# Four cross-attention layers on one core: the first chunk's values in two column halves, and another order of the first loads

### What does this kernel compute?

```python
# one layer, cut
q = heads(x @ Wq)                       # 112 x 320 per batch
for segment in segments(layer):         # text: tokens 0..76; image: the rest; some small groups of 4 tokens
    k = heads(ctx[segment] @ Wk[segment])
    v = heads(ctx[segment] @ Wv[segment])
    out += merge(softmax(q @ k.T / 4) @ v)
x = out @ Wo + bias + x
```

### What was edited?

In layers 0 and 2 the piece `VT` is gone. The first chunk's value piece now runs, for each of the four context slices, one matmul of tokens 0 to 63 with the text weights into partitions 0 to 63 and one of tokens 64 to 127 with the image weights into partitions 64 to 127, at two column positions of the array. ScalarE copies rows 0 to 63 to the text values, and all rows, those of text zeroed, to the image values. Text tokens 64 to 76, the 13 left over, are made for all eight batches together by one piece per layer (`VL`, 104 rows), and a transfer per unit puts a batch's 13 rows in place.

At the start, the second small group's key weights go to ScalarE's queue and the first's ahead of the query weights on the sync queue; their value weights go to the end of the sync queue's first loads; the second context follows the first layer's value weights. The rest of `x`, and the left-over tokens, are loaded on the sync queue behind the first unit's packing transfers. Loads for later groups and layer 1 get later places, and the plan's assumed load times are new.

```diff
 PIECES = [
-    [("K", 0), ("K", 1), ("K", 2), ("VT", 0), ("V", 0), ("V", 1), ("V", 2)],
     [("K", 0), ("K", 1), ("K", 2), ("V", 0), ("V", 1), ("V", 2)],
-    [("K", 0), ("K", 1), ("K", 2), ("VT", 0), ("V", 0), ("V", 1), ("V", 2)],
+    [("K", 0), ("K", 1), ("K", 2), ("V", 0), ("V", 1), ("V", 2)],
+    [("K", 0), ("K", 1), ("K", 2), ("V", 0), ("V", 1), ("V", 2)],
...
+    if s in (0, 2 * B - 1):
+        steps.append((0.05 if s == 0 else 0.70, "VL", s and 2, 0))
...
-ISSUED = {"SP": 14.0, "ACT": 7.0}
-LOADED = {"SP": 17.0, "ACT": 21.0}
-LANDED = {"kip": 7.5, "k": 10.0, "q": 12.0, "v": 19.0, "vip": 21.0, "context": 17.0, "small_k": 17.0, "x": 6.0}
+ISSUED = {"SP": 16.0, "ACT": 8.5}
+LOADED = {"SP": 24.0, "ACT": 22.0}
+LANDED = {"kip": 9.4, "k": 11.0, "q": 16.0, "v": 17.0, "vip": 20.0, "context": 23.0, "small_k": 14.5, "small_v": 24.5}
...
-            for kind, us, after in (("rows", 1.3, ("DVE", "segments", 0, 0)), ("const", 4.0, None), ("WO", 1.3, None)):
-                add("SP", kind, 0, 0, us, 30.0, [packs[-1], packed, after], "later", 2.0)
-            add("ACT", "x", 0, 0, 2.6, 30.0, [("ACT", "q2", 0, 1), ("ACT", "Sv", 0, 0)], lag=6.0)
+            for kind, us, at, moves in (("left", 2.6, 30.0, 4.0), ("rows", 1.3, 30.0, 1.0), ("x", 2.6, 30.0, 3.5),
+                                        ("const", 4.0, slots[1] + 12.0, 2.0), ("WO", 1.3, slots[1] + 20.0, 1.5)):
+                add("SP", kind, 0, 0, us, at, [packs[-1], packed, ("DVE", "segments", 0, 0) if kind == "rows" else None],
+                    "later", moves=moves)
...
-            load_q(0)
             sp.dma_start(CS[:, :, :, :],
                          ins["ctx_small"].rearrange("(k p) g n -> p k g n", p=128)).then_inc(tokens_in, 16)
-            for n in ("S0_k", "S1_k"):
-                load_w(n, WS[n], small_in[0])
+            load_w("S0_k", WS["S0_k"], small_in[0])
+            load_q(0)
             sp.dma_start(IDN[:, :], ins["ident"]).then_inc(ident_in, 16)
             sp.dma_start(IPM[:, :], ins["image_rows"]).then_inc(marks_in, 16)
+            for n in ("S0_v", "S1_v"):
+                load_w(n, WS[n], small_v0_in)
...
+            def load_left():
+                for k in range(NCK):
+                    sp.dma_start(CL[:, k, :, :], ins["ctx0"][:, 128 * k:128 * k + 128, TXT - LEFT:TXT]
+                                 .rearrange("b p t -> p b t")).then_inc(left_in, 16)
...
+            def place_left(u):
+
+                sp.wait_ge(vl_copied, layer(u) // 2 + 1)
+                if u > 2:
+                    sp.wait_ge(pv_done, len(BURSTS) * (u - 2))
+                b = batch(u)
+                sp.dma_start(VT[u % 3][TXT - LEFT:TXT, :, 0:D],
+                             TL[LEFT * b:LEFT * b + LEFT, :].rearrange("p (h c) -> p h c", h=H)).then_inc(vl_in[u % 3], 16)
...
+            def text_left(l):
...
+                for k in range(NCK):
+                    last = mm(MI[0:B * LEFT, 0:C], CL[:, k, :, :].rearrange("p b n -> p (b n)"), W[l]["v"][:, k, :],
+                              start=(k == 0), stop=(k == NCK - 1))
+                last.then_inc(vl_ready, 1)
...
-                elif kind == "VT":
+                elif kind == "V" and two and i == 0:
                     for k in chunks:
-                        last = mm(dst[0:TXT, 0:C], ct[:, k, 0:TXT], W[l]["v"][:, k, :],
-                                  start=(k == 0), stop=(k == NCK - 1))
+                        for p0, name in ((0, "v"), (64, "vip")):
+                            last = mm(dst[p0:p0 + 64, 0:C], ct[:, k, p0:p0 + 64], W[l][name][:, k, :],
+                                      start=(k == 0), stop=(k == NCK - 1), tile_position=(0, p0))
...
+                    if ns == 2:
+                        pe.wait_ge(vl_in[u % 3], 16 * left_nth(u))
...
             load_ctx(0)
             load_x(0, 2, x_first)
-            load_ctx(1)
+            load_v("S1_k", WS["S1_k"], small_in[0])
             load_v("L0_v", WA["v"], w0_in["v"])
             load_v("L0_vip", WA["vip"], w0_in["vip"])
+            load_ctx(1)
...
-                if kind == "VT":
-                    copy(VT[u % 3][0:TXT, :, 0:D],
-                         src[0:TXT, 0:C].rearrange("p (h c) -> p h c", h=H)).then_inc(v_ready, 1)
-                    return
+                if i == 0 and two_segments(u):
+                    copy(VT[u % 3][0:64, :, 0:D], src[0:64, 0:C].rearrange("p (h c) -> p h c", h=H))
...
-                elif kind == "Sv":
-                    load_v("S0_v", WS["S0_v"], small_v0_in)
-                    load_v("S1_v", WS["S1_v"], small_v0_in)
-                elif kind == "x":
-                    load_x(2, B, x_rest)
```

More of the change, by code:

```diff
@@ L30 @@
 HALF = 188
+LEFT = TXT - 64
 LAYERS = 4
@@ L91, in piece_base, with two_segments, left_nth @@
     return sum(len(PIECES[layer(v)]) for v in range(u))
-def v_base(u):
-    return sum(1 for v in range(u) for kind, _ in PIECES[layer(v)] if kind in ("V", "VT"))
+def two_segments(u):
+    return len(SEGS[layer(u)]) == 2
+def left_nth(u):
+    return sum(1 for v in range(u + 1) if two_segments(v) and v % 3 == u % 3)
 def small_nth(u):
@@ L312, in unit_front @@
                           moves=3.2)
-        if u == 0:
-            add("ACT", "Sv", 0, 0, 1.3, 18.0, [("ACT", "q", 0, 5)], moves=4.5)
         weights = past("SP", "W", l) if batch(u) == 0 else None
@@ L325, in unit_front @@
                 if u == 0:
-                    plan.begin[last] = LANDED[{"VT": "v", "V": "vip"}.get(kind, "k" if part == 2 or i == 2 else "kip")]
+                    plan.begin[last] = LANDED["vip" if kind == "V" else "k" if part == 2 or i == 2 else "kip"]
                 elif u == 1:
@@ L348, in unit_front @@
             else:
-                copied = follow("ACT", "v" if kind == "V" else "vt", u, p, 0.5, [last, past("PE", "pv", u - 3, GROUPS - 1)], "v")
+                both = i == 0 and two_segments(u)
+                copied = follow("ACT", "v", u, p, 1.0 if both else 0.5, [last, past("PE", "pv", u - 3, GROUPS - 1)], "v")
                 plan.leaves[copied] = first
+        if two_segments(u):
+            if batch(u) == 0:
+                text = pe("VL", l, 0, passes(C, NCK), [weights])
+                if u == 0:
+                    plan.steps[text][4].append(("SP", "left", 0, 0))
+                plan.takes[text] = "misc"
+                copied = follow("ACT", "VL", l, 0, 0.5, [text])
+                plan.leaves[copied] = text
+            follow("SP", "vl", u, 0, 0.63, [("ACT", "VL", l, 0), past("PE", "pv", u - 3, GROUPS - 1)], then=4.0, moves=0.4)
         pair = u // 2
@@ L358, in unit_front @@
             elif u == 2:
-                plan.steps[q][4].append(("ACT", "x", 0, 0))
+                plan.steps[q][4].append(("SP", "x", 0, 0))
             one = follow("ACT", "q1", pair, part, [0.5, 0.41][part], [q, past("SP", "q", u - 1, len(QPARTS) - 1)])
@@ L368, in unit_front @@
             keys = past("SP", "k", u - 1, (piece_at(u - 1, 2), len(KPARTS) - 1)) if u % 2 else None
-            packed = follow("SP" if u else "ACT", "q", u, r, 1.25, [made, free, keys], then=0.0 if u else 8.0, moves=0.5)
+            packed = follow("SP" if u else "ACT", "q", u, r, 1.25, [made, free, keys], then=0.0 if u else 16.0, moves=0.5)
         if u == 0:
-            for kind, us, after in (("rows", 1.3, ("DVE", "segments", 0, 0)), ("const", 4.0, None), ("WO", 1.3, None)):
-                add("SP", kind, 0, 0, us, 30.0, [packs[-1], packed, after], "later", 2.0)
-            add("ACT", "x", 0, 0, 2.6, 30.0, [("ACT", "q2", 0, 1), ("ACT", "Sv", 0, 0)], lag=6.0)
+            for kind, us, at, moves in (("left", 2.6, 30.0, 4.0), ("rows", 1.3, 30.0, 1.0), ("x", 2.6, 30.0, 3.5),
+                                        ("const", 4.0, slots[1] + 12.0, 2.0), ("WO", 1.3, slots[1] + 20.0, 1.5)):
+                add("SP", kind, 0, 0, us, at, [packs[-1], packed, ("DVE", "segments", 0, 0) if kind == "rows" else None],
+                    "later", moves=moves)
         for n in range(TWOS):
@@ L420, in unit_back @@
                          [past_small("POOL", "w", u), past("SP", "small", [0, 1, 1, 2][l]) if batch(u) == 0 else None,
-                          ("SP", "const", 0, 0)], moves=0.7)
-            ready = follow("POOL", "w", u, 0, 0.9 * small_groups(u), [loaded, past_small("PE", "T", u)], then=6.0)
+                          ("PE", "s", u, TWOS - 1) if u < 2 else None], moves=0.7)
+            ready = follow("POOL", "w", u, 0, 0.9 * small_groups(u), [loaded, past_small("PE", "T", u), ("SP", "const", 0, 0)], then=6.0)
         values = [("ACT", "v", u, p) for p, (kind, _) in enumerate(PIECES[l]) if kind == "V"][-1]
@@ L440, in unit_back @@
             pv = pe("pv", u, g, len(burst) * (0.57 + 0.19 * (len(SEGS[l]) - 1)) + 0.19 * (l == 3 and g > 0),
-                    [e, values, ("POOL", "one", u, 0), before, norms, ("DVE", "G", u, len(PIECES[3]) - 1) if l == 3 else None])
```

(87 more changed lines are left out.)

### What does the profiler show before the change?

How to read it: one execution, slowest core, us unless ns; L and a number is a source line. 1 busy time by engine, 2 the same in 40 slices (tenths; PEclk the granted TensorE clock), 3 DMA queues, 4 the chain that set the end, 5 groups by cost and what they waited for, 6 DMA issues and landing times.

```text
span 1352.5 us, 29834 instructions
## 1 busy us (share of the span) xinstructions
PE 1279.6 (95%) x11939; PEld 906.0 (67%) x11939; DVE 685.5 (51%) x1801; ACT 450.6 (33%) x992; POOL 221.8 (16%) x387
## 2 busy tenths in 40 slices
PE   6669999998999999999999999999999999998985
PEld 4347777776777777777777777766656666565543
DVE  1235555564665555554554545555555555455433
ACT  1113433343344444444433433321322323132130
POOL 2001101111111111110000000012222222222221
PEclk9779999998999999999999999999999999998987
DMA  6986656466665666855555454551322414030000
GB/s 206 164 127 116 115 92 121 67 130 130 109 91 94 102 97 106 144 94 88 90 73 88 75 86 80 80 75 42 47 49 43 74 33 65 17 47 1 13 1 9
DMA packets 145886, 110.96 MB, mean 82 GB/s; under 512 B 87296, under 2 KB 145748, under 8 KB 145748
## 3 DMA queue, kind: packets, MB, share of 16 engines
q1 hardware_dynamic: 113604, 74.46, 38.1%
q10 hardware_dynamic: 32144, 34.60, 10.0%
HBM read 47.04 MB, written 1.35 MB: 36 GB/s over the span
## 4 chain that ended last, share of the span: by engine, by line
PE 86%; DMA 5%; SPq 3%; ACTq 2%; DVE 1%; issue 1%; ACT 1%; POOL 1%; POOLq 0%; DVEq 0%
PE kv L936 14%; PE kv L1074 14%; PE kv L920 9%; PE scores L990 8%; PE scores_t L1025 7%; PE o_acc L1058 7%; PE misc L951 5%; PE kv L912 4%; PE kv L942 3%; PE kv L930 2%; PE kv L926 2%; PE misc L1112 2%; PE misc L956 2%; PE o_acc L1055 2%; PE misc L1109 2%; PE scores_t L1099 1%
## 5 line engine op out<-in xcount | busy, mean ns | idle before, releaser
L1262 ACT ACTIVATE probs<-scores_t 128x448 f32<-128x448 f32 (+3 forms) x480 | 248.3, 541 | 335.6 <-PE scores_t L1025 328.9
L1484 DVE TENSOR_REDUCE neg_max<-scores 112x2 f32<-112x154 f32 (+2 forms) x480 | 304.6, 662 | 74.1 <-PE scores L990 73.7
L1074 PE MATMUL kv<-probs,gram 128*128 128x448 f32 (+1 forms) x480 | 198.9, 553 | 0.0
L1025 PEld LDWEIGHTS scores_t<-q_packed,k_packed 100*128 100x128 bf16 (+3 forms) x1920 | 139.7, 111 | 72.4 <-issue 27.2
L1025 PE MATMUL scores_t<-q_packed,k_packed 100*128 100x112 bf16 (+3 forms) x1920 | 167.2, 216 | 10.5 <-DMA q_packed<-max_parts 3.6
L990 PE MATMUL scores<-k_packed,q_packed 96*112 96x375 bf16 x640 | 159.5, 330 | 11.2 <-DMA k_packed<-k_parts 5.0
L1719 POOL TENSOR_TENSOR k_parts<-k_rest,k_parts 128x367 bf16<-128x367 f32 (+3 forms) x96 | 71.3, 743 | 394.4 <-ACT k_parts L1164 388.0
L1074 PEld LDWEIGHTS kv<-probs,gram 128*128 128x128 f32 (+1 forms) x480 | 85.0, 186 | 75.5 <-issue 70.6
L1556 DVE TENSOR_TENSOR gp<-kv,probs 128x448 f32<-128x448 f32 (+1 forms) x120 | 74.9, 624 | 113.7 <-PE kv L1074 113.5
L1756 POOL TENSOR_TENSOR gp<-gp 128x448 f32<-128x448 f32 x80 | 90.3, 1129 | 249.6 <-DVE gp L1556 249.6
L1481 DVE COPY small_scores<-scores 112x16 f32<-112x16 f32 (+1 forms) x240 | 40.3, 168 | 178.5 <-PE scores L990 176.5
(11 more groups left out here) (146 smaller groups left out, 1505.2 us busy)
## 6 DMA issues: line engine op xcount, KB each, us to landing
k_packed<-k_parts SPq DMA_DIRECT2D x192, 187.5 KB, 6.9
ctx<-in_ctx ACTq DMA_DIRECT2D x32, 750.0 KB, 5.3
q_packed<-q_parts SPq DMA_DIRECT2D x186, 56.0 KB, 3.0
k_packed<-k_parts SPq DMA_DIRECT2D x192, 23.5 KB, 5.4
k_packed<-k_parts SPq DMA_DIRECT2D x192, 23.4 KB, 5.0
small_v_rep<-small_v ACTq DMA_DIRECT2D x40, 100.0 KB
q_packed<-q_parts SPq DMA_DIRECT2D x186, 14.0 KB, 2.9
wb_k<-in_S_k SPq DMA_DIRECT2D x3, 640.0 KB, 9.5
```

Of the source, the lines that this page charges most:

```text
L1025: last = mm(ST[n % 2][0:r, j * SQ:(j + 1) * SQ], KP[u % 3][0:XROWS, h, 128 * c:128 * c + r], QP[u % 3][0:XROWS, h, :], start=True, stop=True)
L1074: m = mm(dst[0:r, 0:4 * SQ], GM[u % 3][j][0:rj, 128 * (i - j):128 * (i - j) + r], PT[gn % 3][0:rj, j, :], start=(j == 0), stop=(j == i))
L1262: nc.scalar.activation(PT[gn % 3][0:r, c, :], ST[n % 2][0:r, 0:4 * SQ], ACT.Exp, scale=SCALE).then_inc(exp_done, 1)
L1484: last = v.tensor_reduce(MX[:, s * H + h:s * H + h + 2], SB_[0:SQ, :, t0:t1], AX.X, ALU.max, negate=True)
```

### How long did it take before?

| what | value |
|---|---|
| time, median of 3 runs | 1349.32 us (1344.69 to 1351.87) |
| profiled execution | 1354.41 us, its span 1352.5 us |
| TensorE (PE) busy | 1279.6 us, 95% of the span |
| VectorE, ScalarE, GpSimd busy | 685.5, 450.6, 221.8 us |
| chain that ended last | PE 86%, DMA 5%, SP queue 3% |

### Did it help?

The edit saved 1.4% of the run time.

The changed kernel takes 1330.32 us (median of 4 runs, 1329.06 to 1331.95) beside 1350.59 us for the kernel before on the same chip: ratio 0.9858, 95% interval 0.9823 to 0.9892, so 20 us faster. The forecast was 1306 us, with 1288 to 1324 as its range: the side is right, and half of the gain is missing. The profiled span is 1329.6 us (1352.5 before).

The account below looks back on a forecast made before the run. The prediction took TensorE to bound the first and third layers, and saw it starved at the start. It summed 1349.3 - 30.5 (halves, net) - 13 (start) to about 1306 us, 8 times in 10 between 1288 and 1324.

Parts of the forecast that it names:

- TensorE bounds layers 0 and 2, and what leaves it leaves the time: In the two layers with two segments, TensorE was taken as the bound, busy 309.23 of 310.00 us; work removed saves time.
- Two halves in the time of one, 2.18 us saved per unit, two pieces of 2.18 us back: First-chunk values: overlapping column halves save 34.9 us over 16 units; left-over pieces return 4.4 us; net 30.5 us.
- The start gives 13 us: At the kernel's start, reordered loads were to remove one TensorE wait and others like it, and part of another: 13 us.
- two waits of TensorE at the start: At the start: 4.52 us for ScalarE's value copy, and 7.50 us before the third unit's queries.
- The first half of the step: At the start: taking late loads off ScalarE's queue removes TensorE's 4.52 us wait for the value copy, and others like it.
- the 7.50 us wait before the third unit's queries: TensorE's start wait, read as VectorE hanging on constants that land late; expected to go in part.
- The left-over tokens cost unit after unit: Way to the other side: loads and placements delay 16 units' values 3 us each, 48 us, about 1354 us; slower 0.02.

### Why half of the gain came and half did not

The main cause of the 20 us is the overlap of the two column halves of the first chunk's values in layers 0 and 2. With the same matmuls issued so that other work stood between the halves, the kernel took 1355.7 us, against 1330.3 with them side by side and 1350.6 before the change (1351.5 on the chip of that run): the whole gain was gone. The main cause of the shortfall is one wait at the start: VectorE waited 19.0 us for constants that the change had pushed to the end of a long queue of transfers, and TensorE 17.35 us for VectorE. With only these six loads moved to the first loads, the kernel took 1311.8 us, which lies in the range of the forecast.

- **TensorE bounds layers 0 and 2, and what leaves it leaves the time: right.** It is busy 309.23 of 310 us in a window of layer 2 before and 308.47 after, and all of layer 2's 250.43 us after (264.27 of 264.30 before): layer 2's time fell by what its work fell, 13.9 us. In layer 0 it held only in part. Pulling the halves apart cost 17.1 us in layer 2, but 7.7 us in the start and layer 0 together: TensorE worked 11.3 us longer there and stood still 3.7 us less, so a part of what the overlap frees there is spent waiting.
- **Two halves in the time of one, 2.18 us saved per unit, two pieces of 2.18 us back: right in size.** Over the whole span TensorE is busy 27.1 us less (1252.5 for 1279.6), where 30.5 were due; layer 2 alone is 13.9 us shorter, where 8 x 2.18 less one left-over piece, 15.3, were due. A half piece takes 1.23 us from its start to the next work where four passes alone took 1.09; in 32 half pieces that is an estimate of 4.5 us, more than the 3.4 that are missing. The Trainium skill, in "TensorE: Matmul & The Clock Gate", Part 3 on packing small matmuls, says that matmuls at different tile positions run concurrently in the array; the trace agrees for two column positions, with starts 0.01 us apart.
- **The start gives 13 us: wrong, and this is the step that failed.** The forecast had two waits of TensorE at the start go in the main, 13 us less of standing still. Measured, TensorE stands still 4.2 us more than before (77.1 for 72.9 us of the span). The halves alone, with the loads in their old order, took 1334.7 us, so by the medians the new order of the loads was worth 4.4 us and not 13. The start and layer 0 together are 9.7 us shorter, where 13 and 15.3 were forecast. The first half of the step held: ScalarE's queue no longer kept its value copies waiting, TensorE's 4.52 us wait on it was gone, and the second unit's keys began 17.6 us earlier (33.33 for 50.88 us). But behind these keys TensorE waited 7.14 us for packed queries, and the first unit's scores began only 2.1 us earlier (43.43 for 45.51). Then TensorE lost 17.35 us, from 73.5 to 90.8 us.
- **Where the 17.35 us come from.** The change moved the rest of `x` from ScalarE's queue to the sync queue, put the left-over tokens ahead of it, and gave the constants a later place in the plan (`slots[1] + 12.0` in the diff, 30.0 before). From 25.6 to 85.8 us that queue issues one transfer after another, about 0.6 us each and up to 2.7 us for the loads of `x`. Before, the constants came right behind the first unit's packing transfers. Now the left-over tokens (4.0 us of issue time), `x` (6.7 us) and, as the largest part, the second unit's packed keys with the first placement of left-over rows (17.0 us, to 77.9 us) stand between: the boxes are issued at 82.55 us, at 62.42 before, though the row begins 6.1 us earlier. The plan's box mask does not list the constants among what it depends on, so it keeps its place on VectorE right behind the first unit's scores, and VectorE, which works in order, stops there. Behind it stand the small groups' probabilities and the remainder of the third unit's queries (`q_rest`), which must be taken out of the accumulator `misc` before TensorE can turn the first unit's maxima in it. TensorE's clock is granted at 0.50 of full speed (1.2 of 2.4 GHz) in the window from 70 to 90 us, in which it was busy for 3.45 us, and at 0.87 with the constants loaded early, when it was busy for 15.56 us in the same window.
- **Two remedies, one cause.** With the constants loaded early the wait fell from 17.35 to 3.22 us and the time by 18.5 us; TensorE then stands still 10.4 us less than before the change (62.5 for 72.9), near the 13 that were forecast. With the loads left late and the mask planned two units later, the wait fell to 2.8 us and the time by 12.0 us. If the row of issues itself had been the bound, the second could not have helped.
- **Why the forecast did not see it.** It read the 7.50 us wait before the third unit's queries as VectorE waiting for constants that landed late, and yet it put no price on the later place that the change gives these constants. The trace of before says otherwise. Its chain of work in order of time (start, us, what):

```profile
65.21 16.59 DMA small_v<-gram
81.80 0.02 issue
81.82 1.37 ACTq L1303
```

  ScalarE's timeline of the kernel before, and then VectorE's (idle time before, and what ended it, in brackets):

```profile
84.44 0.44 ACT L1164 ACTIVATE v<-kv 111x320 f32<-111x320 f32 x1 [11.69 <-issue]
```

```profile
85.61 0.51 DVE L1459 TENSOR_TENSOR q_rest<-misc,q_parts 128x336 f32<-128x336 f32 x1 [7.43 <-ACT q_parts L1164]
```

  The store of the small groups' values took 16.59 us to land; ScalarE, which loads them back, stood behind it, and VectorE behind ScalarE. The constants, issued by 62.85 us, landed 9.4 us after the boxes' issue, at about 71.8, long before VectorE reached the mask at 87.72. After the change VectorE reached the mask at 67.4 and the boxes landed at 86.4. They were no wait before; they became one. The row that was read named the releaser of TensorE and not what VectorE waited for in its turn.
- **The left-over tokens cost unit after unit: did not happen as such.** TensorE shows no wait for placed rows in any of the traces. But with the halves alone, in the old start, the four loads of the left-over tokens held the sync queue for 9.93 us, the store of the small groups' values behind them was issued 8.8 us later than before, and the kernel took 1334.7 us: 8.1 us came by the end of layer 0 and 13.5 in layer 2, where 15.3 each were due. That the runs of 52 bytes are the reason is not shown: in the kernel before, three other transfers held the queue for 8.41 us at the same place.

What stays open: why layer 1 differs by up to 6.5 us between seven kernels that do nearly the same work there (243.9 to 250.4 us), and what sets TensorE's clock at the end of layer 3. The layer took 541.9 to 542.8 us in four kernels, with a granted clock of 0.60 to 0.61 in the last 20 us, and 544.6 to 544.9 us in three others, the changed one among them, with 0.52.

### What carries over to other kernels?

When loads are reordered at the start, list for every engine what waits in its program order, not only what the work needs: a load that nothing urgent uses can still stop an engine whose next instruction asks for it, and issuing it at 19 us in place of 82 us was worth 18.5 us here. A wait that goes away can uncover the next one: ask what each engine would come to, and when, without the waits that the change removes. A plan that fixes the order must know every wait that the program makes. Two f32 matmuls of 64 output rows at two column positions cost the time of one here, as long as no matmul over all columns stood between them.

### What did the runs show of the hardware?

Issued as two text matmuls and then two image matmuls, at two column positions, the first image pass still began 0.01 us after the first text pass (204.60 and 204.59 us), ahead of the three text passes that stand before it in the program. The eight passes took 1.24 us, for 1.23 us when issued in turn, and the kernel took 1331.7 us for 1330.3. One after another, eight passes of one half took 2.30 us (207.62 to 209.92), in the kernel in which other work stood between the halves. The Trainium skill, in "TensorE: Matmul & The Clock Gate", Part 3 on packing small matmuls, has matmuls starting and ending strictly in program order; this trace differs in the starts, and the 1.24 us bear it out. With other pieces' matmuls between the halves, no such pull ahead is seen: the image half began at 210.75 us, and the kernel took 25.4 us longer.

The same four loads in runs of 52 bytes took 3.98 us of the sync queue's issue time in one kernel and 9.93 us in another. In the kernel before, three issues of packed segments took 8.41 us at the place of the 9.93, and in the kernel with the 9.93 they took 3.44 us right behind: the issue time of a transfer here depends on when it is issued.
